# One Swin kernel, the 32 matmuls of v per chunk issued in another order, with one semaphore step for both image halves

## The chip, the cores and the metric

The kernel runs on one core of a Trainium2 chip. The metric is the device time of one execution in microseconds; a profiled execution gives one more time and a trace of every instruction. Engines are named as in the profile: PE (TensorE, matmuls), DVE (VectorE), ACT (ScalarE), POOL (GpSimd) and SP (which issues the DMAs).

## The reference

An input of 8 images with 64 channels and 64 x 64 pixels passes four layers: a non-local attention over all 4096 pixels, a second attention of that kind, a Swin stage, and an adaptive blur with normalization. The change touches the Swin stage alone. Cut to its core, that is:

```
t = layernorm(x, pe_g, pe_b)                       # over 64 channels
for i, shift in enumerate((0, 4)):                 # two blocks
    h = layernorm(t, n1g, n1b); h = roll(h, -shift)
    xw = windows of 8 x 8 pixels                   # 64 windows an image, 64 tokens each
    q, k, v = xw @ qkv_w + qkv_b                   # 8 heads of 8 channels
    a = softmax(q k^T * scale + bias (+ mask))     # per window and head, 64 x 64
    t = t + (a v) @ pw + pb                        # windows put back, rolled back
    h2 = layernorm(t, n2g, n2b)
    t = t + gelu(h2 @ f1w + f1b) @ f2w + f2b
```

## The kernel before, in words

One program runs the four layers one after the other. `_swin` (line 824 on) is called twice, for the block without a shift (tiles named w0, first in time) and for the shifted one (w1). The trace prints the tiles of both without that digit, as `w_v`, `w_lin_a`.

A block works through 8 images, each in 4 chunks of 16 image rows: 8 rows from the upper half of the image, 8 from the lower half. The channels of the upper 8 rows (h = 0) lie on partitions 0 to 63, those of the lower (h = 1) on 64 to 127, so a tile [128, 512] is a chunk. There are 32 chunks a block. A chunk has 8 pairs of windows (NW = 8), and attention works on two such pairs at a time, a quad, so 4 quads a chunk.

Every engine has its program written out by hand. They all walk through `steps()`, which yields for each iteration four steps u = 0 to 3. In one iteration the chunk `a` is normalized and gets its q, k and v, the chunk between is in attention, chunk `c` is in the projection and the MLP, `f` in its last addition. So the program of an engine in a step is a fixed list of small groups; each begins with waits on semaphores and ends with a step of one. An engine does its list in order: what waits, holds up all behind it.

PE's list of the fourth step (u = 3), in order: `scores` of the next quad (line 1240), `values` (line 1291, the v matmuls), `hidden` (1321, first MLP layer), `products` of the quad before (1263, probabilities times v), `transposes` (1248), and in the block without shift `first_mean` (1207) of a later chunk. In the next step it begins with `scores` again, which needs ACT's copy of the transposed probabilities (`w_pt`, line 1037), since scores and transposes share the PSUM tile `sp`.

`values` on PE waits until DVE has taken k and q out of `lin_a` (qk_done), then computes v into that PSUM tile. A matmul takes 64 partitions of `hw` (the normalized chunk; one window, 64 tokens) and the weights `wv`, and writes 64 partitions by 64 columns. For image half h it reads partitions 64 h to 64 h + 63, which is one row half of PE's array, and writes bank 1 - h. For window `par` of a pair it writes partitions 64 par to 64 par + 63, which is one column half of the array. So there are four quarters of the array, one for each (h, par), and 8 matmuls for each quarter: 32 in a call. Each fp32 matmul of the source shows as two in the trace. The semaphore `v_ps` is stepped after each image half, h = 1 first.

`values(a, h)` on DVE (lines 1156 to 1164) waits for its half, and adds the bias of v in two instructions (par 0 and 1, line 1160), which also store v to SBUF and step `v_done`. DVE's list at u = 3 is: `add_bias` (1113) and `maxima` (1120) of the next quad, `values(a, 1)`, `values(a, 0)`, `outputs` (1130, 1132) of the quad before, and in the block without shift a `centre` (1098) of a later chunk. `v_done` is waited for by `first_mean` of the block without shift (the first two of the four steps, since it overwrites bank 0), by `query_key` (1282), and by `products` of a chunk's first quad.

ACT's list at u = 3: `gelu` of the two halves (1048, after `hidden`; a table load stands ahead of it), the copy of the transposed probabilities (1037), the squares (1011, no shift only) and the exponentials (1031, with a table load). The input of `hidden` is ACT's `scaled` of norm2 (1026, tile `w_h`), made at the end of u = 2. POOL subtracts the maxima (987), takes powers (970) and masks keys (981).

The two loops at the heart of it:

```
for h in (1, 0):
    r = slice(64 * h, 64 * h + 64)
    for i in range(NW):
        for par in range(2):
            ins = e.matmul(lin_a[64 * par:64 * par + 64, 1 - h, i * C:i * C + C], hw[r, i], wv[r],
                           start=True, stop=True)
    ins.then_inc(v_ps, 1)
```

`scores` is written with its four blocks of the array in turn inside its loop over r (h, then hg), `products` with the two column halves in turn.

Of the kernel before, what the change touches and what calls it, by code (L numbers as in the profile page):

```python
# [823 lines left out]
def _swin(nc, keep, name, x_in, w, x_out, shifted):  # L824
# [10 lines left out]
    NW = 8  # L835
# [13 lines left out]
    with ExitStack() as ctx:  # L849
# [52 lines left out]
        qk_ps, qk_done, v_ps, v_done = [sem(n) for n in ("qk_ps", "qk_done", "v_ps", "v_done")]  # L902
# [178 lines left out]
        def _(e):  # L1081
# [72 lines left out]
                    .then_inc(qk_done, 1)  # L1154

            def values(a, h):
                e.wait_ge(v_ps, a * 2 + 2 - h)
                for par in range(2):
                    r = slice(64 * par, 64 * par + 64)
                    e.tensor_tensor(  # L1160
                        v[r, a % 2, h, :, :, par, 0:HD],
                        lin_a[r, 1 - h].rearrange("p (w a b d) -> p w a b d", w=NW, b=2, d=HD)[:, :, :, par],
                        vb[r].rearrange("p (a b d) -> p a b d", b=2, d=HD)[:, :, par].unsqueeze(1)
                        .broadcast_to([64, NW, 4, HD]), ALU.add).then_inc(v_done, 1)

            for it, u, a, b, c, f in steps():
# [19 lines left out]
                if u == 3 and has_a:  # L1186
                    values(a, 1)
                    values(a, 0)
# [13 lines left out]
        def _(e):  # L1202
# [81 lines left out]

            def values(a):
                e.wait_ge(qk_done, a * 2 + 2)
                for h in (1, 0):
                    r = slice(64 * h, 64 * h + 64)
                    for i in range(NW):
                        for par in range(2):  # L1290
                            ins = e.matmul(lin_a[64 * par:64 * par + 64, 1 - h, i * C:i * C + C], hw[r, i], wv[r],
                                           start=True, stop=True)
                    ins.then_inc(v_ps, 1)

            def turn_o(c):
                e.wait_ge(out_done, c * 8 + 8)
# [32 lines left out]
            for it, u, a, b, c, f in steps():  # L1329
# [8 lines left out]
                if u == 3 and has_a:  # L1338
                    values(a)
# [616 lines left out]
```

## Time and profile before

| | us |
|---|---|
| median of 3 runs | 6077.33 |
| lowest, highest | 6075.85, 6081.31 |
| profiled execution, its time | 6078.6 |
| its span in the trace | 6076.8 |
| PE busy | 5592.6 (92%) |
| DVE busy | 4286.6 (71%) |
| ACT busy | 3924.1 (65%) |
| POOL busy | 2596.5 (43%) |

The span is that of the trace, from the first to the last instruction; the time of an execution is a little longer. Busy shares are over the whole program, four layers with different limits, so they tell little on one of them. The two attentions take the time up to about 3689 us, the two Swin blocks run from about 3739 to 4680 and from about 4738 to 5630, and the blur takes the rest. An instruction's row has its start, its length, engine, line and tiles; in brackets stands how long the engine was idle before it, and who ended the wait. A row of the windows has the stretch, its length, then the busy time of PE, PEld (weight loads), DVE, ACT and POOL with the number of instructions that touch the stretch behind each as (x...), the granted clock of PE (1.00 is 2.4 GHz), DMA share and GB/s. A window on one line of the code has PE and PEld alone, and a very short one tells how many matmuls were in flight.

### The profile page before, as it was taken

How to read it: one execution, taken by the hardware profiler on the slowest of the kernel's cores; microseconds unless marked ns; L12 is line 12 of the kernel's file. 1: busy time of each engine (PE TensorE's matmuls, PEld its weight loads, DVE VectorE, ACT ScalarE, POOL GpSimd, SP SyncE). 2: the span in 40 equal slices, each digit the busy share in tenths (PEclk: the TensorE clock that was granted, in tenths of full speed). 3: DMA queues.
4: the chain of work that ended last, by engine and by line, in shares of the span. 5: the costliest groups of instructions: out<-in, count | busy, mean ns of one | idle time of the engine just before them, and what ended most of it. 6: DMA issues, size and time to landing. Idle time of an engine off the chain costs nothing. (4 is left out here: it accounts for less than half of the span.)

```text
span 6076.8 us, 106230 instructions
## 1 busy us (share of the span) xinstructions
PE 5592.6 (92%) x42656; PEld 2451.0 (40%) x42656; DVE 4286.6 (71%) x6781; ACT 3924.1 (65%) x4349; POOL 2596.5 (43%) x2260
## 2 busy tenths in 40 slices
PE   6999999999999978999999997999998799999566
PEld 2222222222222222222222223666665566666355
DVE  6666666666666638999999995766665566666477
ACT  4777777777777755777776773555554455555465
POOL 2565665666566641222112213555554455555000
PEclk9999999999999988999999997999998899999688
DMA  1110101011010012111111100000000111111243
GB/s 32 25 25 17 27 15 32 9 34 25 15 27 9 15 27 47 39 39 28 25 25 39 32 15 22 19 21 21 19 19 19 24 21 19 23 19 17 74 128 91
DMA packets 214412, 179.02 MB, mean 29 GB/s; under 512 B 175713, under 2 KB 178529, under 8 KB 204705
## 3 DMA queue, kind: packets, MB, share of 16 engines
q1 hardware_dynamic: 213920, 172.23, 12.8%
q8 instruction: 338, 5.54, 0.4%
q14 instruction: 154, 1.25, 0.1%
HBM read 112.78 MB, written 47.71 MB: 26 GB/s over the span
## 5 line engine op out<-in xcount | busy, mean ns | idle before, releaser
L214 POOL TENSOR_TENSOR a_sum_p<-a_sum_p,a_p 128x512 f32<-128x512 f32 x960 | 1231.4, 1283 | 733.1 <-ACT a_p L265 731.0
L265 ACT ACTIVATE a_p<-a_s_ps 128x1024 f32<-128x1024 f32 x1024 | 1042.2, 1018 | 435.1 <-PE a_s_ps L460 429.3
L714 DVE TENSOR_SCALAR_CACHE_REDUCE a_p<-a_s_ps 128x1024 f32<-128x1024 f32 x1024 | 1212.8, 1222 | 69.8 <-PE a_s_ps L778 39.8
L680 ACT ACTIVATE a_p<-a_p,a_nrow 128x4096 f32<-128x4096 f32 x256 | 949.8, 3711 | 412.9 <-DVE a_nrow L717 412.9
L473 PE MATMUL a_acc<-a_p,a_vt 128*64 128x512 f32 x4096 | 1104.2, 617 | 0.6 <-ACT a_accs L251 0.6
L790 PE MATMUL a_acc<-a_p,a_vs 128*64 128x512 f32 x4096 | 1000.8, 610 | 1.0
L345 DVE TENSOR_SCALAR_CACHE_REDUCE a_srow<-a_s_ps 128x1024 f32<-128x1024 f32 x512 | 626.5, 1224 | 345.7 <-PE a_s_ps L448 345.7
L355 DVE TENSOR_REDUCE a_mparts<-a_s_ps 128x1 f32<-128x1024 f32 x512 | 626.3, 1223 | 239.0 <-PE a_s_ps L448 239.0
L987 POOL TENSOR_TENSOR w_p<-w_p,w_nmx 128x1024 f32<-128x1024 f32 x256 | 486.7, 1901 | 568.8 <-DVE w_nmx L1120 568.8
L448 PE MATMUL a_s_ps<-a_ks,a_qs 96*128 96x512 f16 x2048 | 627.2, 388 | 17.7 <-DMA a_ks<-a_hb 12.9
L460 PE MATMUL a_s_ps<-a_qs,a_ks 97*128 97x512 f16 x2048 | 620.6, 385 | 2.6 <-DMA a_qs<-a_mrow 2.1
L642 POOL TENSOR_TENSOR a_rz<-a_z,a_minus_one 128x1 f32<-128x1 f32 x256 | 140.5, 549 | 1126.2 <-ACT a_p L680 1126.2
L273 ACT ACTIVATE a_srow<-a_srow,a_zb 128x1024 f32<-128x1024 f32 x512 | 583.4, 1140 | 13.8 <-DVE a_zb L353 13.8
L1113 DVE TENSOR_TENSOR w_p<-w_sp,w_bias 128x1024 f32<-128x1024 f32 x256 | 313.5, 1225 | 288.0 <-PE w_sp L1240 288.0
L460 PEld LDWEIGHTS a_s_ps<-a_qs,a_ks 97*128 97x128 f16 x2048 | 119.0, 98 | 791.8 <-issue 698.4
L790 PEld LDWEIGHTS a_acc<-a_p,a_vs 128*64 128x64 f32 x4096 | 251.3, 137 | 416.9 <-issue 414.7
L970 POOL TENSOR_TENSOR w_rstd<-w_var,w_minus_half 128x8 f32<-128x8 f32 x160 | 263.1, 1645 | 356.9 <-ACT w_var L1015 356.9
L778 PE MATMUL a_s_ps<-a_qs,a_ks 32*128 32x512 f16 x2048 | 372.5, 389 | 42.8 <-DMA a_ks<-a_packed 20.4
L1037 ACT ACTIVATE w_pt<-w_sp 128x1024 f32<-128x1024 f32 x256 | 260.8, 1019 | 217.0 <-PE w_sp L1248 216.9
L473 PEld LDWEIGHTS a_acc<-a_p,a_vt 128*64 128x64 f32 x4096 | 202.7, 134 | 435.8 <-issue 423.0
L1240 PE MATMUL w_sp<-w_kb,w_q 32*64 32x256 f32 x4096 | 288.1, 395 | 56.9 <-ACT w_pt L1037 52.4
L778 PEld LDWEIGHTS a_s_ps<-a_qs,a_ks 32*128 32x128 f16 x2048 | 95.4, 91 | 579.1 <-DVE a_p L714 508.6
(167 smaller groups left out, 7453.0 us busy)
## 6 DMA issues: line engine op xcount, KB each, us to landing
bl_s<-bl_drow SPq DMA_DIRECT2D x8, 2048.0 KB, 7.2
a_xa<-x SPq DMA_DIRECT2D x8, 1024.0 KB, 7.5
a_xr<-x SPq DMA_DIRECT2D x16, 512.0 KB, 6.8
a_rden<-a_rrow SPq DMA_DIRECT2D x64, 128.0 KB, 2.9
after_attention<-a_res SPq DMA_DIRECT2D x64, 128.0 KB, 2.4
a_xa<-after_attention SPq DMA_DIRECT2D x8, 1024.0 KB, 7.5
a_xr<-after_attention SPq DMA_DIRECT2D x16, 512.0 KB, 8.5
a_qs<-a_packed SPq DMA_DIRECT2D x32, 256.0 KB, 4.7
```

What stands on the lines that cost most here:

```text
L214: e.tensor_tensor(sum_p[:, y], sum_p[:, y], p[:, kt % NP, CH:UQ], ALU.add).then_inc(addp_done, 1)
L265: e.activation(p[:, kt % NP], s_ps[:, slot_b(kt)].rearrange("p a n -> p (a n)"), ACT.Exp).then_inc(exp_done, 1)
L273: e.activation(row, row, ACT.Exp, bias=zb[:, g % 2, t:t + 1], accum_out=zp[:, g % 2, t, c:c + 1])\
L345: e.tensor_scalar(srow[:, (g * ZT + t) % 2, c], piece, 1.0, None, ALU.mult, ALU.max, accum_out=mparts[:, y, t, c:c + 1]).then_inc(max_done, 1)
L355: e.reduce_max(mparts[:, y, t, c:c + 1], piece, AXX).then_inc(max_done, 1)
L448: ins = e.matmul(s_ps[:, slot_a(a), j], qs[0:96, y, q:q + 128], ks[0:96, y, k:k + CH], start=True, stop=True)
L460: ins = e.matmul(s_ps[:, slot_b(kt), j], ks[:, y, kt * 128:kt * 128 + 128], qs[:, y, q + j * CH:q + j * CH + CH], start=True, stop=True)
L473: ins = e.matmul(acc[64 * j:64 * j + 64, :], vt[:, y, kt], p[:, kt % NP, j * CH:j * CH + CH], start=kt == 0, stop=kt == KT - 1)
L680: e.activation(p[:, s], p[:, s], ACT.Exp, bias=nrow[:, s:s + 1], accum_out=z[:, s:s + 1]).then_inc(exp_done, 1)
L714: e.tensor_scalar(p[:, s, c * PW:c * PW + PW], s_ps[:, c % 2].rearrange("p a n -> p (a n)"), 1.0, None, ALU.mult, ALU.max, accum_out=nm[:, ...
L790: ins = e.matmul(acc[64 * h:64 * h + 64, b], vs[:, s], p[:, s, n * CH:n * CH + CH], start=kt == 0, stop=kt == KT - 1)
L987: e.tensor_tensor(p[:, n % 2].rearrange("p (h m) -> p h m", m=WT), p[:, n % 2].rearrange("p (h m) -> p h m", m=WT), nmx[:, n % 2].unsqueez ...
```

## The change

PE's loops over v are put in another nesting: the image half is now the innermost loop, so each matmul goes to another row half than the one before it, and four in a row go to the four quarters. The semaphore is stepped once, behind all 32. DVE's two waits (for h = 1 and for h = 0) both become a wait for that one step.

```diff
--- before.py
+++ after.py
@@ -1154,7 +1154,7 @@
                     .then_inc(qk_done, 1)
 
             def values(a, h):
-                e.wait_ge(v_ps, a * 2 + 2 - h)
+                e.wait_ge(v_ps, a + 1)
                 for par in range(2):
                     r = slice(64 * par, 64 * par + 64)
                     e.tensor_tensor(
@@ -1284,13 +1284,13 @@
 
             def values(a):
                 e.wait_ge(qk_done, a * 2 + 2)
-                for h in (1, 0):
-                    r = slice(64 * h, 64 * h + 64)
-                    for i in range(NW):
-                        for par in range(2):
+                for i in range(NW):
+                    for par in range(2):
+                        for h in range(2):
+                            r = slice(64 * h, 64 * h + 64)
                             ins = e.matmul(lin_a[64 * par:64 * par + 64, 1 - h, i * C:i * C + C], hw[r, i], wv[r],
                                            start=True, stop=True)
-                    ins.then_inc(v_ps, 1)
+                ins.then_inc(v_ps, 1)
 
             def turn_o(c):
                 e.wait_ge(out_done, c * 8 + 8)
```

## Rows read from the trace of the kernel before

**Rows 1.** Windows of the two Swin blocks, all engines

```profile
3738.69:4662.00 923.31, 894.82 (x12270) 633.32 (x12266) 634.53 (x944) 520.03 (x683) 517.88 (x346) 0.98 0.08 18
4755.00:5630.00 875.00, 793.67 (x11334) 556.89 (x11334) 582.56 (x870) 475.48 (x589) 462.66 (x311) 0.99 0.14 19
```

**Rows 2.** Windows of one turn (v group to v group) in each block, at full clock

```profile
3967.06:3995.77 28.71, 27.96 (x394) 19.73 (x391) 20.12 (x30) 16.73 (x23) 16.48 (x11) 1.00 0.09 20
5238.90:5266.49 27.59, 25.16 (x369) 17.72 (x365) 18.74 (x28) 15.32 (x20) 14.86 (x10) 1.00 0.15 21
```

**Rows 3.** Timeline of PE, fourth step of a turn in the first block

```profile
4023.45 1.09 PE L1240 MATMUL w_sp<-w_kb,w_q 32*64 32x256 f32 x16
4024.48 1.91 PE L1291 MATMUL w_lin_a<-w_wv,w_hw 64*64 64x64 f32 x64
4026.32 1.13 PE L1321 MATMUL w_lin_f<-w_h,w_w 64*128 64x512 f32 x4
4027.37 1.11 PE L1263 MATMUL w_o_ps<-w_v,w_pt 128*64 128x18 f32 x32
...
4029.35 1.02 PE L1207 MATMUL w_lin_a<-w_x,w_mean_w 128*128 128x512 f32 x2
4030.72 1.09 PE L1240 MATMUL w_sp<-w_kb,w_q 32*64 32x256 f32 x16 [0.34 <-ACT w_pt L1037]
```

**Rows 4.** Timeline of DVE in the same step

```profile
4027.01 1.77 DVE L1160 TENSOR_TENSOR w_v<-w_lin_a,w_vb 64x256 f32<-64x256 f32 x4
...
4029.11 0.29 DVE L1132 TENSOR_TENSOR w_o<-w_o_ps,w_rz 128x128 f32<-128x128 f32 x1
4030.48 0.69 DVE L1098 TENSOR_TENSOR w_xc<-w_x,w_lin_a 128x512 f32<-128x512 f32 x1 [1.08 <-PE w_lin_a L1207]
```

**Rows 5.** Line 1291 (v): durations (min/median/max), two windows; line 1240 (scores): a window

```profile
L1291 PE MATMUL w_lin_a<-w_wv,w_hw x4096: 218/218/365, 3738.7 to 5602.1; 64*64 64x64 f32 x196
...
4025.05:4025.06 0.01, 0.01 (x8) 0.01 (x6) 1.00 0.00 0
4025.42:4025.43 0.01, 0.01 (x14) 0.01 (x9) 1.00 0.00 0
...
4023.45:4023.48 0.03, 0.03 (x4) 0.03 (x4) 1.00 0.00 0
```

**Rows 6.** Timeline of ACT in the same step

```profile
4024.30 0.81 ACT L1026 ACTIVATE w_h<-w_xn,w_cols 128x512 f32<-128x512 f32 x1 [1.67 <-DVE w_xn L1102]
4025.13 1.28 ACT L1048 ACT_TABLE_LOAD   x1
4027.47 1.27 ACT L1048 ACTIVATE w_g<-w_lin_f,w_cols 128x512 f32<-128x512 f32 x2 [1.06 <-PE w_lin_f L1321]
```

**Rows 7.** Timeline of PE, then ACT, fourth step in the second block

```profile
5238.90 1.91 PE L1291 MATMUL w_lin_a<-w_wv,w_hw 64*64 64x64 f32 x64
5240.74 1.13 PE L1321 MATMUL w_lin_f<-w_h,w_w 64*128 64x512 f32 x4
...
5245.15 1.09 PE L1240 MATMUL w_sp<-w_kb,w_q 32*64 32x256 f32 x16 [1.20 <-ACT w_pt L1037]
...
5238.72 0.81 ACT L1026 ACTIVATE w_h<-w_xn,w_cols 128x512 f32<-128x512 f32 x1 [1.90 <-DVE w_xn L1102]
```

**Rows 8.** Timelines of PE and DVE at the first call of the second block

```profile
4737.77 3.32 PE L1291 MATMUL w_lin_a<-w_wv,w_hw 64*64 64x64 f32 x64
...
4740.30 1.77 DVE L1160 TENSOR_TENSOR w_v<-w_lin_a,w_vb 64x256 f32<-64x256 f32 x4
4743.07 1.22 DVE L1113 TENSOR_TENSOR w_p<-w_sp,w_bias 128x1024 f32<-128x1024 f32 x1 [1.00 <-PE w_sp L1240]
```

**Rows 9.** Windows: a turn with half clock, then the first and last such stretch

```profile
4053.18:4085.14 31.96, 31.22 (x394) 22.34 (x390) 20.15 (x30) 16.99 (x23) 16.53 (x11) 0.89 0.08 18
...
4075.10:4081.90 6.80, 6.80 (x34) 5.59 (x35) 2.25 (x4) 2.30 (x4) 3.54 (x2) 0.50 0.00 1
5495.04:5498.45 3.41, 3.41 (x23) 1.25 (x17) 1.69 (x2) 2.02 (x2) 0.00 (x0) 0.50 0.02 5
```

## The prediction, written before the changed kernel ran

> **What bounds the kernel now.** I read the windows by stage first. The Swin blocks, the only place that the change touches, run from 3739 to about 5630 us. In the first block PE is busy 895 of 923 us, in the second 794 of 875 us; DVE, ACT and POOL are far below that [rows 1]. So PE sets the pace there, and the next question is whether it really works back to back. One turn of the pipeline (one chunk) takes 28.71 us in the first block, with PE idle for 0.75 of it, and 27.59 us in the second, with PE idle for 2.43 [rows 2]. The timeline of PE around the changed line shows the order of a fourth step: scores, v, hidden, products, transposes, the mean, scores again [rows 3]. Each group starts where the one before ends. The one idle stretch shown is 0.34 us before the scores, where PE waits for ACT's copy of the transposed weights. The v group's 64 matmuls last 1.91 us. DVE's timeline is the third view [rows 4]: its additions of v start at 4027.01 with no idle time before them, right behind the maxima.
>
> **What the 64 matmuls do in 1.91 us.** Each matmul of the source shows as two in the trace, so 32 become 64. One lasts 218 ns [rows 5], so first start to last start is 1.91 - 0.22 = 1.69 us, 26.4 ns from one to the next. The windows on that line count how many are in flight: 8 while one image half works alone and 14 at 4025.42, where the end of the half h=1 and the beginning of h=0 run side by side. This is the row on which I build. The present order keeps PE on two quarters (one row half, the two column halves in turn). Where by chance all four are at work, nearly twice as many matmuls are under way, with the same 218 ns each. The scores are written in the four-in-turn order already: four of them are in flight within the first 0.03 us [rows 5].
>
> **The change, part by part.**
> (1) Order of the matmuls. None is added or removed, and the values written and their places stay. With two quarters at work, 32 matmuls of the products (two column halves in turn) take 1.11 - 0.22 = 0.89 us from first to last start [rows 3], though only 18 elements move in each instead of 64. The v halves run in such rounds of two as well: two halves one after the other would be about 1.8 us, less the overlap, and 1.69 is what is there. With four per round, 64 matmuls need as many rounds as 32 do now: 0.89 us, the lower bound. The upper bound comes from the 14 in flight: 218 / 14 = 15.6 ns a matmul, times 64 = 1.00 us. I take 0.94, between the two, as the half has the longer row of 64 elements. The group then saves 1.69 - 0.94 = 0.75 us (0.69 to 0.80).
> (2) The semaphore. PE steps once per chunk, not twice; DVE's first half now waits for both halves. All of v lies in PSUM at 4024.48 + 0.94 + 0.22 = 4025.64, and DVE comes for it at 4027.01 [rows 4]: 1.37 us of cover. Even at today's speed the second half is there at 4026.39, so cover remains 0.62 us. Behind that wait on DVE stand the reciprocal, the outputs (4029.11) and the centring; with no wait added none of them moves. Cost: nothing.
> (3) What is late next. All behind v on PE comes 0.75 us earlier; each releaser must be there. The hidden layer would start at 4025.57; ACT has its input ready at 4024.30 + 0.81 = 4025.11 [rows 6], 0.46 to spare. The gelu would start at 4026.72; its table is loaded at 4025.13 + 1.28 = 4026.41, 0.31 to spare: the tightest place. The transposes would start at about 4027.7; they need DVE's bias addition, which stands ahead of v in DVE's list and so is over before 4027.01. The mean at 4028.60 overwrites the bank that DVE empties with its first two additions by 4027.01 + 0.89 = 4027.90, 0.70 to spare. DVE's centring waits for that mean; it would come at 4029.73, and DVE is free at 4029.40. ACT's copy and the scores behind it move along with the transposes, and so does the 0.34 us wait. All later waits of the turn hang on the scores. So nothing takes the gain back in the first block.
> (4) The second block has the same order without the mean: v at 5238.90, hidden at 5240.74, scores after an idle 1.20 us for ACT's copy [rows 7]. That copy follows PE's transposes, so it comes with them. ACT's input for the hidden layer is ready at 5239.53 against 5239.99, and its table load stands right behind as in the first block. It shifts by 0.75 us as well, and the 1.20 stays.
> (5) How often. Each block has 32 calls. The first call of a block runs at half clock (3.32 us, twice the present length and so twice the saving). In the first block DVE reaches v only behind its own maxima, and the mean on PE needs what DVE has stored, so I count nothing. In the second the scores follow directly; they would come earlier, and DVE's bias addition of 4743.07 could start when v is stored, at 4740.30 + 1.77 = 4742.07: 1.0 us [rows 8]. Sum: 62 x 0.75 + 1.0 = 47.5 us (44 to 50).
>
> The profiled execution took 6078.6 us for a span of 6076.8, 1.8 around it, and is 1.3 above the median of 6077.33. The sum is of this execution, and nothing in it depends on that 1.3, so I take it from the median: 6077.3 - 47.5 = 6029.8; rounded, **6030 us**.
>
> **The clock.** Nine times in steady work the granted clock falls to half, 1.2 for 2.4 GHz (four in the first block, five in the second; first and last in [rows 9]). The long stretches (6.8 us, the four of the first block and one of the second) make a turn longer by 31.96 - 28.71 = 3.25 us; the four short ones (3.41 us) cost at most half their length, 1.7 us [rows 2, 9]. Together that is at most 5 x 3.25 + 4 x 1.7 = 23 us. The first begins 21.9 us behind the start of v (4053.18 to 4075.10), far from that group. The change does not touch the work there, but it shortens the turn, so where falls hit will differ. I keep nine as likeliest; four fewer or four more of the dear ones is 13 us either way.
>
> **Rivals.**
> A: a limit of the whole array. If PE can start a matmul only each 26 ns or so, whatever quarter it goes to, then today's 26.4 ns is that limit, the new order has nothing to win, and the time stays at 6077. For it: the products with 18 elements run no faster than v with 64. Against it: 14 in flight instead of 8, and four scores begun within 0.03 us. I give it 0.06. The Trainium skill, "TensorE: Matmul & The Clock Gate", section "Wait — 56ns, not 53.3ns?", speaks for it: starts never come closer than about 25 ns however few columns move; by that page, as an estimate, the group keeps 1.6 us, the sum is 64 x 0.09 = 6 us and the time 6071. By rows 5 the trace disagrees with it where several quarters are at work.
> B: the gain is caught within the turn. If ACT's input or its gelu table is late by half of the saving, as when the table load starts later than I read, PE or ACT waits and about 0.4 us a turn is left: 62 x 0.4 = 25, 6052 us. Against it: 0.31 and 0.46 us to spare. 0.06.
> C: slower. The changed group itself: alternating row halves at each matmul might make the quarters exclude each other, with a weight load between. If only the overlap of the halves is lost, the group takes 2 x 0.89 = 1.78 us first to last, +0.09 x 64 = 6 us, no more than a measurement's grain. If every matmul needs a round to itself (8 in flight now is 218 / 8 = 27 ns each, two a round, so 54 ns), it takes 3.5 us: 1.8 x 64 = +115, 6192 us, and DVE waits too, as v would come at 4028.2. It decides from the point at which a matmul costs more than 26.4 ns. Against it stand the scores in that very order. 0.03.
> D: half clock strikes about twice as often because the turn is 0.75 us shorter: +23, 6053 us. Nothing but the present count speaks on it. 0.07.
> The forecast gets 0.78. That the change does not do what it says I see no way for: the loops cover the same 32 products.
>
> **Numbers.** The range is the forecast's own: 50 saved and four dear falls fewer gives 6014, 44 saved and four more gives 6046. It leaves out A, B, C, D (0.22) but for the mild cases of D. What this kernel's measurement tells from no change is about 0.2%, 12 us. Faster by more: forecast, B and D, 0.91; within: A, 0.06; slower: C, 0.03.
>
> **What would show it.** In the profile after: the v group as one stretch of 64 matmuls with 1.16 us instead of 1.91, still 218 ns each; 14 to 16 in flight in its middle instead of 8; hidden 1.09 us after v's start instead of 1.84; turns of 27.96 and 26.84 us; DVE's additions of v still without idle time; the waits of 0.34 and 1.20 us for ACT's copy unchanged. A is right if 8 in flight and 1.91 stay. B is right if PE idles before hidden, or the waits for ACT's copy grow. C shows as a longer group. D shows in the number of stretches at half clock. I am wrong if the turns at full clock are not shorter by 0.69 to 0.80 us.

## The result and the profile after

The changed kernel takes 6031.31 us (median of 6 runs, 6026.92 to 6036.89) against 6085.12 us of the kernel before in 6 runs (6075.85 to 6097.01). The ratio is 0.9911, 95% interval 0.9898 to 0.9925: 54 us less, 46 to 62. The profiled executions differ by 46.3 us (span 6030.5 after 6076.8). The three later runs of the kernel before, at 6089 to 6097 us, account for the difference between these two figures: against the median of its first three, 6077.33, the change is 46.0.

The timeline of PE in the changed kernel, the fourth step of a turn in the first block, answers to [rows 3]:

```profile
4078.96 1.16 PE L1291 MATMUL w_lin_a<-w_wv,w_hw 64*64 64x64 f32 x64
4080.06 1.13 PE L1321 MATMUL w_lin_f<-w_h,w_w 64*128 64x512 f32 x4
4081.11 1.11 PE L1263 MATMUL w_o_ps<-w_v,w_pt 128*64 128x18 f32 x32
...
4083.09 1.02 PE L1207 MATMUL w_lin_a<-w_x,w_mean_w 128*128 128x512 f32 x2
4084.46 1.09 PE L1240 MATMUL w_sp<-w_kb,w_q 32*64 32x256 f32 x16 [0.34 <-ACT w_pt L1037]
```

The v group is 1.16 us long instead of 1.91; from first to last start that is 0.94 us. The hidden layer starts 1.10 us behind v, not 1.84. Everything behind it has kept its distance to the hidden layer, and the idle 0.34 us before the scores is the same.

The line of v, then a window of 0.01 us in the middle of that group, answer to [rows 5]:

```profile
L1291 PE MATMUL w_lin_a<-w_wv,w_hw x4096: 218/218/365, 3740.1 to 5557.9; 64*64 64x64 f32 x196
...
4079.40:4079.41 0.01, 0.01 (x16) 0.01 (x9) 1.00 0.00 0
```

A matmul still lasts 218 ns, but 16 touch that window, where one half alone had 8. From first to last start the group needs 0.94 us for 63 steps, 15 ns a step (1.69 / 63 = 27 before). So some 218 / 15 = 14.5 are in flight on the mean, and the window catches one or two more. The single starts in the trace come in rounds of four, with steps of 7, 7, 6 and then 38 or 39 ns: a quarter begins one every 58 ns. The old order has rounds of two, with steps of 7 and 51 ns, and so the same 58 ns.

DVE in the same step [rows 4], then ACT [rows 6]:

```profile
4081.50 1.77 DVE L1160 TENSOR_TENSOR w_v<-w_lin_a,w_vb 64x256 f32<-64x256 f32 x4
...
4083.59 0.29 DVE L1132 TENSOR_TENSOR w_o<-w_o_ps,w_rz 128x128 f32<-128x128 f32 x1
4084.22 0.69 DVE L1098 TENSOR_TENSOR w_xc<-w_x,w_lin_a 128x512 f32<-128x512 f32 x1 [0.33 <-PE w_lin_a L1207]
```

```profile
4078.78 0.81 ACT L1026 ACTIVATE w_h<-w_xn,w_cols 128x512 f32<-128x512 f32 x1 [1.68 <-DVE w_xn L1102]
4079.62 1.28 ACT L1048 ACT_TABLE_LOAD   x1
4081.22 1.27 ACT L1048 ACTIVATE w_g<-w_lin_f,w_cols 128x512 f32<-128x512 f32 x2 [0.32 <-PE w_lin_f L1321]
```

DVE still goes from its maxima to v's additions without idle time. Its centring now waits 0.33 us for PE's mean instead of 1.08. ACT's gelu waits 0.32 us for the hidden layer instead of 1.06. So both came nearer to being late, by 0.75 and 0.74 us, and neither is.

The second block, PE, answers to [rows 7]:

```profile
5229.14 1.16 PE L1291 MATMUL w_lin_a<-w_wv,w_hw 64*64 64x64 f32 x64
5230.23 1.13 PE L1321 MATMUL w_lin_f<-w_h,w_w 64*128 64x512 f32 x4
...
5234.64 1.09 PE L1240 MATMUL w_sp<-w_kb,w_q 32*64 32x256 f32 x16 [1.21 <-ACT w_pt L1037]
```

Windows of one turn in each block at full clock, as in [rows 2], then a turn in each block with a stretch at half clock, as in [rows 9]:

```profile
3967.12:3995.08 27.96, 27.21 (x395) 18.98 (x391) 20.12 (x30) 16.73 (x23) 16.49 (x11) 1.00 0.09 21
5229.14:5255.98 26.84, 24.41 (x368) 16.98 (x364) 18.73 (x28) 15.34 (x20) 14.87 (x10) 1.00 0.15 22
4162.84:4192.47 29.63, 28.89 (x395) 20.11 (x391) 20.12 (x30) 16.88 (x23) 16.52 (x11) 0.94 0.08 20
5282.82:5311.11 28.29, 26.10 (x369) 17.56 (x365) 18.74 (x28) 15.22 (x20) 14.87 (x10) 0.94 0.14 20
```

A turn is 27.96 us (28.71 before) and 26.84 (27.59). PE's busy time fell by the same 0.75 us, its idle time (0.75 and 2.43) stayed, and DVE, ACT and POOL did the same work.

**Where the 46 us lie in the span.** From the first v group of a block to its last, the first block went from 901.6 to 873.5 us and the second from 862.6 to 846.3: 28.1 and 16.3. Of either, 31 turns x 0.75 = 23.2 is the change. What is left, 4.9 less in the first and 6.9 more in the second, is the clock and the run-in of a block. The starts of the v groups divide it up. The first two turns of a block take 56.15 and 56.00 us (before, after) in the first block, 53.37 and 54.51 in the second, so the four together lost 1.0 where 4 x 0.75 = 3.0 would be the change. The other 29 turns of each block won 29 x (0.746 + 0.743) = 43.2, and less half clock in them 2.3. Ahead of the Swin blocks 1.4 us were lost, between them and behind them 3.3 won. The order of instructions on every engine but PE is unchanged.

### The profile page after: what moved, and what is told of

Its sections match the earlier page's. It is cut to its first block and busy times, and to the rows that moved or that the text cites. A ratio compares the mean times of both kernels' runs of the same rounds, so it can differ in the third digit from the quotient of the medians.

```text
span 6030.5 us, 106230 instructions
## 1 busy us (share of the span) xinstructions
PE 5538.2 (92%) x42656; PEld 2400.2 (40%) x42656; DVE 4284.8 (71%) x6781; ACT 3924.4 (65%) x4349; POOL 2599.6 (43%) x2260
```

## The experiments

The diffs show the lines that tell the orders apart. Runs 1 and 2 are cut against the kernel before, runs 3 to 9 against the kernel after, run 10 against run 9. Runs 3 to 8 and 10 were timed once each.

**1. The step alone.** The old order, one step behind all 32 and DVE's waits as in the change:

```diff
-                e.wait_ge(v_ps, a * 2 + 2 - h)
+                e.wait_ge(v_ps, a + 1)
...
                 for h in (1, 0):
...
-                    ins.then_inc(v_ps, 1)
+                ins.then_inc(v_ps, 1)
```

> The order of the matmuls stays as before, two quarters at a time; only the semaphore is merged into one step behind all 32, and DVE waits for it twice. My theory (the order alone makes the gain, the merged step costs nothing): v group 1.91 us in the timeline, turns of 28.71 and 27.58 us, DVE's additions of v without idle time before them (0.62 us of cover left), time as the kernel before within 0.2%. Rival (the merged step is part of the gain, by fewer semaphore steps on PE): group shorter than 1.91 us or turns shorter than 28.71. Rival (the merged step has a price that the new order covers): DVE idle before line 1160 and turns longer than 28.71.

Measured: ratio to before 1.000 (0.999 to 1.0011), 6084.43 us (10 runs) beside 6085.08 (13). PE's timeline, then DVE's:

```profile
4021.94 1.91 PE L1291 MATMUL w_lin_a<-w_wv,w_hw 64*64 64x64 f32 x64
4023.78 1.13 PE L1321 MATMUL w_lin_f<-w_h,w_w 64*128 64x512 f32 x4
...
4024.48 1.77 DVE L1160 TENSOR_TENSOR w_v<-w_lin_a,w_vb 64x256 f32<-64x256 f32 x4
```

The group has its old 1.91 us, turns are 28.71 us, and DVE comes to v at 4024.48, 0.63 us after the last matmul's end (4021.94 + 1.91), with no idle time. The merged step neither gains nor costs.

**2. The order alone.** Four quarters in turn, `v_ps` stepped once for each half:

```diff
+                for i in range(NW):
+                    for par in range(2):
+                        for h in (1, 0):
...
+                            if i == NW - 1 and par == 1:
+                                ins.then_inc(v_ps, 1)
```

> The new order with four quarters in turn, but v_ps stepped twice, behind the last matmul of either image half (the last two of the 32), and DVE waits as before. My theory: all of the gain is here: first to last start 0.94 us, group 1.16 us, turns of 27.96 and 26.84 us at full clock, time of the kernel after (about 0.991 of before). Rival (the merged step carries part of the gain): turns between 27.96 and 28.71.

Measured: ratio 0.9908 (0.9891 to 0.9926), 6028.29 us; turns of 27.96 and 26.84 us:

```profile
3989.32 1.16 PE L1291 MATMUL w_lin_a<-w_wv,w_hw 64*64 64x64 f32 x64
```

The whole gain lies in the order.

**3. The column half innermost.**

```diff
-                for i in range(NW):
-                    for par in range(2):
-                        for h in range(2):
+                for i, par, h in [(i, par, h) for i in range(NW) for h in range(2) for par in range(2)]:
```

> Four quarters in turn, but the column half is innermost and the row half next: (h0,par0), (h0,par1), (h1,par0), (h1,par1). My theory (what counts is that four successive matmuls lie in four quarters): the same 0.94 us from first to last start, group 1.16, turns 27.96. Rival (the row half has to change at each matmul): longer, up to the 1.69 us of before.

**4. Two row halves in turn, one column half for 16 matmuls.**

```diff
-                for i in range(NW):
-                    for par in range(2):
-                        for h in range(2):
+                for i, par, h in [(i, par, h) for par in range(2) for i in range(NW) for h in range(2)]:
```

> Row halves in turn at each matmul, but the column half stays for 16 matmuls: first par 0, then par 1. Two quarters at a time, the other pair than before. My theory (time goes by the number of quarters at work): as before, about 1.69 us from first to last start (the two stretches of 16 overlap a little), group 1.91, turns 28.71. Rival (changing row halves is itself what helps, since weight loads then go beside the matmuls): 0.94 us.

PE's timeline and the matmuls in flight of the run with columns innermost, then of that with two row halves:

```profile
3987.56 1.16 PE L1288 MATMUL w_lin_a<-w_wv,w_hw 64*64 64x64 f32 x64
...
3988.00:3988.01 0.01, 0.01 (x16) 0.01 (x9) 1.00 0.00 0
```

```profile
3997.57 1.91 PE L1288 MATMUL w_lin_a<-w_wv,w_hw 64*64 64x64 f32 x64
...
3998.10:3998.11 0.01, 0.01 (x8) 0.01 (x6) 1.00 0.00 0
```

Columns innermost: 1.16 us, 16 in flight, turns of 27.96 us, 6022.82 us (one run). Two row halves: 1.91 us and 8 in flight, exactly the old price with the other pair of quarters, turns of 28.71 us; 6090.64 us (one run). Changing row halves is not what helps. The number of quarters at work is.

**5. One quarter at a time**, 8 matmuls of the source in a row in each:

```diff
+                for i, par, h in [(i, par, h) for h in (1, 0) for par in range(2) for i in range(NW)]:
```

> The 32 matmuls quarter by quarter, 8 in a row in each, one semaphore step behind all. It prices one quarter at a time and tests the cover of DVE's wait. My theory: a quarter begins a matmul each 58 ns or so, 64 of them 3.7 us, less three overlaps at the borders of the quarters of about 0.1 to 0.2 us each: 3.2 to 3.5 us from first to last start, group about 3.5. v is complete at about 4028.1 on the clock of the kernel before, 1.1 us behind the time at which DVE comes for it, so here line 1160 shows idle time of about 1 us; turns longer by 1.5 to 1.9 us (30.2 to 30.6). Rival (weight loads or the array's start rate set 26 ns a matmul whatever the quarter): 1.69 us and turns of 28.71.

PE, the matmuls in flight, three windows from the group's start on, then DVE:

```profile
3985.81 3.40 PE L1288 MATMUL w_lin_a<-w_wv,w_hw 64*64 64x64 f32 x64
3989.15 1.13 PE L1318 MATMUL w_lin_f<-w_h,w_w 64*128 64x512 f32 x4
...
3986.30:3986.31 0.01, 0.01 (x4) 0.01 (x2) 1.00 0.00 0
3985.81:3985.95 0.14, 0.14 (x2) 0.14 (x3) 1.00 0.00 0
3985.81:3986.53 0.72, 0.72 (x12) 0.72 (x13) 1.00 0.00 0
3985.81:3986.57 0.76, 0.76 (x14) 0.76 (x15) 1.00 0.00 0
```

```profile
3989.25 1.79 DVE L1160 TENSOR_TENSOR w_v<-w_lin_a,w_vb 64x256 f32<-64x256 f32 x4 [0.82 <-PE w_lin_a L1288]
```

At most four are in flight. Two matmuls have begun in the first 0.14 us and twelve in 0.72, so a quarter that works alone begins one every 0.58 / 10 us, 58 ns, the same as each of two or of four. With 4, 8 and 16 in flight for one, two and four quarters the rate is in proportion. What sets the 58 ns within a quarter (the matmul, the load of its weights or the handing over) no run here separates. The group takes 3.40 us, 3.19 from first to last start, just under the low end that I had put (3.2). DVE now waits 0.82 us for v: here the single step's wait does show. The turn is 30.20 us, 1.49 longer than before, all of it the longer group (3.40 - 1.91); DVE's wait added nothing. The run took 6194.77 us, 112 more than the kernel before beside it (6082.62). 62 turns by 1.49 are 92 of them; its second block has 14 stretches at half clock behind its first turn, where the kernel before has 5.

**6 and 7. Two, and four, matmuls in a row in each quarter.** The four quarters still come in turn, with j innermost over two (four) window pairs:

```diff
+                for i, par, h in [(i + j, par, h) for i in range(0, NW, 2) for par in range(2) for h in range(2) for j in range(2)]:
```

> Four quarters in turn, but two matmuls of the source (four of the trace) in a row in each quarter. It asks how far ahead PE looks for a matmul of a free quarter. Theory X (it looks some 8 trace matmuls ahead, as read from the old order, where the half h=0 began when 6 of h=1 were still to start): only two quarters get work at a time in part of the stretch; first to last start between 0.94 and 1.9 us, likely near 1.2 to 1.7. Rival Y (it looks 16 or more ahead): 0.94 us as in the kernel after. Rival Z (strictly in order): over 1.9 us.

> As the run with two in a row, with four of the source (eight of the trace) in a row in each quarter. Theory X (looks about 8 ahead): near the time of one quarter at a time, 2.8 to 3.4 us from first to last start. Rival Y (looks 32 ahead): 0.94 us. Rival Z (strictly in order, no overlap but at borders): as the run with one quarter at a time.

PE's timeline of the one, then of the other with a window from its start on:

```profile
3967.90 1.30 PE L1288 MATMUL w_lin_a<-w_wv,w_hw 64*64 64x64 f32 x64
```

```profile
3971.80 2.69 PE L1288 MATMUL w_lin_a<-w_wv,w_hw 64*64 64x64 f32 x64
...
3971.80:3972.10 0.30, 0.30 (x6) 0.30 (x7) 1.00 0.00 0
```

Less the 0.22 of the last matmul, 1.08 us for two in a row and 2.47 for four, beside 0.94 for one and 3.19 for eight. Strictly in order, at 58 ns a quarter, four matmuls of the trace in a row would hold up the next quarter by 3 x 58 ns, and 16 such stretches would take some 2.8 us, not 1.08. So PE does start matmuls of a free quarter ahead of earlier ones whose quarter is taken, and only from among the next few. Two in a row cost 0.14 us a turn (28.10 us; 6039.08 in all). Four in a row cost the whole gain and 0.78 us a turn more than before (29.48 against 28.71). Y and Z fall in both. X's wide range (0.94 to 1.9) holds the first, below its likely 1.2; for the second X expected 2.8 us or more and 2.47 came.

The starts in the traces show how far ahead PE gets. Which quarter a start belongs to is read from the beat of 58 ns. In run 5 the second quarter begins when 13 of the first one's 16 have begun (the 14th start falls within 0.76 us, 7 ns behind the 13th). In run 7 it begins after 5 of 8 (six starts within 0.30 us), in run 6 after 1 of 4. In the old order the half h = 0 begins after 26 of 32, 13 in each of two quarters. Each time three matmuls of a quarter are still to start. So the count that fits all four is three waiting in each quarter, and not a fixed number over the whole array; the 6 that I had read from the old order were three in each of two.

**8. A quarter of v.** Only i = 0 and 1 are computed, 8 matmuls of 32; the rest of v is left out.

```diff
+                for i, par, h in [(i, par, h) for i in range(2) for par in range(2) for h in range(2)]:
```

> Only the matmuls of 2 of the 8 window pairs are made, 8 instead of 32, in the new order; the v of the other six stays what was in the bank. It asks how much more could be saved at this place. First to last start about 0.25 us, so PE is free 0.70 us earlier than in the kernel after. My theory (what is late next is ACT): the hidden layer would start 0.70 us earlier, but ACT's input for it has only 0.46 us to spare and the gelu table 0.31: the turn shortens by 0.3 to 0.5 us to 27.5 or 27.6 in the first block, and PE or ACT shows the wait (PE before line 1321 for ACT, or the gelu right behind its table load). Rival (nothing else is near): all of the 0.70 us, turns of 27.26 us. Rival (the turn is already held by another engine): 27.96 stays.

PE, then ACT:

```profile
3988.06 0.46 PE L1288 MATMUL w_lin_a<-w_wv,w_hw 64*64 64x64 f32 x16
3988.75 1.13 PE L1318 MATMUL w_lin_f<-w_h,w_w 64*128 64x512 f32 x4 [0.22 <-ACT w_h L1026]
3989.80 1.11 PE L1263 MATMUL w_o_ps<-w_v,w_pt 128*64 128x18 f32 x32
```

```profile
3987.88 0.81 ACT L1026 ACTIVATE w_h<-w_xn,w_cols 128x512 f32<-128x512 f32 x1 [1.66 <-DVE w_xn L1102]
3988.71 1.28 ACT L1048 ACT_TABLE_LOAD   x1
3990.01 1.27 ACT L1048 ACTIVATE w_g<-w_lin_f,w_cols 128x512 f32<-128x512 f32 x2
```

The group is 0.70 us shorter than in the kernel after, the turn only 0.41 (27.55 us). PE now waits for ACT's input of the hidden layer: 3987.88 + 0.81 = 3988.69. ACT's gelu starts right where its table load ends (3988.71 + 1.28 = 3989.99). The hidden layer starts 0.69 us behind v instead of 1.10, and that is the 0.41. The next scores come 4.40 us behind it in both kernels, so it is the input, and not the table, that holds the turn. The next limit is the ACT work that I had named, at 0.41 us beyond the change.

**9. v put into the idle stretch of the second block.** The kernel after, and in the shifted block alone PE's fourth step runs scores, products, hidden, transposes, v; DVE takes `outputs` ahead of v's additions (PE's part of the diff):

```diff
-                if u == 3 and has_a:
+                late = shifted and u == 3
+                if u == 3 and has_a and not late:
                     values(a)
+                if late and quad(n - 1):
+                    products(n - 1)
                 if u == 3 and has_c:
                     hidden(c)
-                if quad(n - 1):
+                if quad(n - 1) and not late:
                     products(n - 1)
...
                 if quad(n):
                     transposes(n)
+                if late and has_a:
+                    values(a)
```

> The kernel after, and in the shifted block alone v is put where PE idles 1.20 us: PE's fourth step there is scores, products, hidden, transposes, v; DVE takes the outputs before v's additions. If v fills the idle stretch, PE's next scores come about 0.9 us earlier; DVE is then the later one (v complete about 0.2 us behind the new scores' start less 0.4, its additions of 1.77 us end about 0.45 us behind the time at which the scores are ready), so I expect turns of 26.84 - 0.45 = 26.4 us, 26.0 at best, in the second block, 27.96 unchanged in the first: 14 us less than the kernel after, ratio to before about 0.989. Rival (the wait only moves, as the chain scores, bias, maxima, outputs on DVE sets the turn): 26.84 or longer, with DVE's wait for PE's v growing in place of PE's wait for ACT's copy.

**10. The same with the hidden layer ahead of the products.**

```diff
-                if late and quad(n - 1):
-                    products(n - 1)
                 if u == 3 and has_c:
                     hidden(c)
-                if quad(n - 1) and not late:
+                if quad(n - 1):
                     products(n - 1)
```

> As the run with the late v, but the hidden layer stays ahead of the products. PE then waits for ACT's input of the hidden layer (about 0.7 us), the transposes start about 0.6 us later than there. I expect turns of 26.3 to 26.6 us in the second block; the rival as there.

PE and DVE in the second block of run 9, then its window of one turn:

```profile
5236.51 1.09 PE L1244 MATMUL w_sp<-w_kb,w_q 32*64 32x256 f32 x16
...
5240.66 1.16 PE L1295 MATMUL w_lin_a<-w_wv,w_hw 64*64 64x64 f32 x64
5242.06 1.09 PE L1244 MATMUL w_sp<-w_kb,w_q 32*64 32x256 f32 x16 [0.24 <-ACT w_pt L1037]
...
5241.89 1.78 DVE L1160 TENSOR_TENSOR w_v<-w_lin_a,w_vb 64x256 f32<-64x256 f32 x4 [1.25 <-PE w_lin_a L1295]
5243.71 1.23 DVE L1113 TENSOR_TENSOR w_p<-w_sp,w_bias 128x1024 f32<-128x1024 f32 x1
...
5240.66:5267.03 26.37, 24.45 (x365) 16.97 (x364) 18.74 (x28) 15.23 (x20) 14.87 (x11) 1.00 0.16 22
```

PE, then DVE of run 10, then windows of a turn at full clock and of two turns with stretches at half clock:

```profile
5232.69 1.09 PE L1244 MATMUL w_sp<-w_kb,w_q 32*64 32x256 f32 x16
5234.40 1.13 PE L1325 MATMUL w_lin_f<-w_h,w_w 64*128 64x512 f32 x4 [0.61 <-ACT w_h L1026]
...
5238.80 1.09 PE L1244 MATMUL w_sp<-w_kb,w_q 32*64 32x256 f32 x16
...
5240.56 1.23 DVE L1113 TENSOR_TENSOR w_p<-w_sp,w_bias 128x1024 f32<-128x1024 f32 x1
...
5237.52:5264.56 27.04, 24.52 (x365) 16.97 (x364) 18.83 (x28) 15.32 (x19) 14.86 (x11) 1.00 0.15 22
5318.68:5348.83 30.15, 27.79 (x365) 19.62 (x364) 18.87 (x28) 15.43 (x19) 14.77 (x11) 0.89 0.14 19
5348.83:5377.42 28.59, 26.06 (x365) 17.75 (x364) 18.93 (x28) 15.31 (x19) 15.01 (x11) 0.94 0.14 20
```

Run 9 is the fastest complete kernel of this study: 6007.53 us (4 runs), ratio 0.9875 (0.9859 to 0.9892). Its turn is 26.37 us, 0.47 below the kernel after, as expected (26.4), and its rival falls. It is 24 us faster than the kernel after, not the 14 expected. The turns account for 31 x 0.47 = 14.6; another part is the clock, which falls 4 times in its second block, and 9 times there in the kernel after. PE's wait for ACT's copy fell from 1.21 to 0.24 us. The scores come 5.55 us behind those of the step before (5236.51 to 5242.06), against 5229.14 - 1.02 to 5234.64, that is 6.52, in the kernel after. Of the 0.97 us won there DVE gives back 0.50: its bias addition of 5243.71 starts right behind v's additions, later than the scores are ready.

Run 10 missed my figure (26.3 to 26.6). PE waits 0.61 us for ACT's input, so v comes later, and DVE's bias addition starts 7.87 us behind the step's scores (5232.69 to 5240.56) where run 9 has 7.20 (5236.51 to 5243.71). The turn at full clock is 27.05 us. On top of it, from the seventh turn of the second block on, two of every four to six turns hold stretches at half clock, 30.15 and 28.59 us. The run took 6044.82 us.

## Why the prediction was right

**The total.** 6030 was forecast and 6031.31 measured, and that it came within 2 us is luck in part. The sum of 47.5 us stands beside 46.3 in the profiled pair and 54 (46 to 62) in the medians over all runs. It was 62 x 0.75 + 1.0; the 58 steady turns bore 43.2 of it, the first two turns of the blocks lost 1.0 instead of winning 4.0 (3.0 and the 1.0 of the first call), and the clock (2.3) and the rest of the program (1.9) made up for it.

**The order (step 1).** Right in its mechanism: 0.94 us from first to last start, 0.75 us saved. Runs 2, 3 and 4 show that the order alone does it, by four quarters at work instead of two. That it holds to the hundredth is luck, as 0.94 was picked between two bounds, 0.89 and 1.00. The beat gives it exactly: a quarter has 16 matmuls, the second of them 0.11 us behind the first and then 14 steps of 0.058, and the four quarters begin within 0.02.

**The semaphore (step 2).** Right: run 1 changes nothing. Run 5 shows the wait once v is late enough, 0.82 us of DVE idle, where even then the turn grew only by the longer group.

**What is late next (step 3).** Right in the first block. Spare were, by the rows after, 4080.06 - 4079.59 = 0.47 us for ACT's input (0.46 predicted), 0.32 for the gelu table (0.31), and 0.33 for DVE's centring (predicted 4029.73 - 4029.40 = 0.33). Run 8 reached the first two and was held at 0.41 us. I had called the table the tightest place; the turn was set by the input of the hidden layer, though, as run 8's wait of PE shows.

**The second block (step 4).** Right: 26.84 us, the idle 1.20 us stayed (1.21), and run 9 is what can be made of it.

**How often (step 5).** 58 of the 62 turns saved 0.75 us; the first two of each block did not, as the result section shows. The 1.0 us of the second block's first call did not come. In the execution after, PE reached that call at full clock, and at half clock before. In runs 2 and 3 the call is at half clock as before, and the first two turns take 52.63 and 52.64 us against 53.37: 0.74 less, where 2 x 0.75 + 1.0 was predicted. The clock behind the call differs there too, so what caught the rest stays open. Nor is the call twice as long as a steady one: 3.32 against 1.91 us is 1.74 times.

**The clock.** The count was off, the cost was not. I kept nine stretches, five of them long. The execution after has twelve behind the run-in of each block: one of 6.8 us and eleven of 3.4. They cost 3.3 + 2 x 1.67 + 9 x 1.45 = 20 us, against 22 before.

**The rivals.** A is refuted: up to 16 in flight, one begun every 15 ns. The Trainium skill, "TensorE: Matmul & The Clock Gate", section "Wait — 56ns, not 53.3ns?", has a floor of about 25 ns between starts. The trace disagrees with it for matmuls in different quarters; within one quarter the starts on this line are 58 ns apart, so that no run tests it there. B did not come: in a steady turn nothing was caught. C is refuted for the order of the change, and run 5 gives the price of one quarter at a time, 1.49 us a turn rather than the 1.8 that I had worked out, since the borders of the quarters overlap. D did not come here, but the kind of effect exists: run 10, and run 7 below.

## What to carry to other kernels

When matmuls use only a part of PE's array, count those in flight by a very short window on their line: the count went in proportion to the quarters at work, and each quarter started one every 58 ns here. Windows that grow from the group's start give that beat more exactly than the count does. Order the loops so that neighbouring matmuls go to different quarters; two in a row in each cost little (0.14 us of the 0.75), four in a row all of it and 0.78 us more. Then look for the next thing to be late before counting the gain in full: here all of the 0.75 us came through, and only 0.41 of a further 0.70.

## What was not expected of the hardware

The stretches at half clock can lock to the turn. In run 7, with its longer v group, every turn of the second block holds one, from the third on alternately a short and a long one. Windows of two turns in a row there:

```profile
4960.95:4992.58 31.63, 29.21 (x369) 21.07 (x365) 18.86 (x28) 15.59 (x20) 14.94 (x10) 0.89 0.13 18
4992.58:5022.38 29.80, 27.64 (x368) 19.13 (x365) 18.83 (x28) 15.06 (x20) 14.87 (x10) 0.94 0.14 20
```

By the first block a full-clock turn of run 7 is 29.49 us, and the second block's is 1.12 to 1.13 us shorter in all kernels whose groups stand in this order, so about 28.4. The turns of 31.63 and 29.80 us are 3.3 and 1.4 above that, some 67 us over the block's third to last turn; the run took 6173.78 us. So two orders of the same matmuls can differ by far more than the difference of their groups. I only saw this; no run here tells what sets the places of the falls.
